# One-word loads of the experts' numbers for each tile, instead of one load for eight tiles

## The diff under test

The load of many words at the start of each group of eight tiles goes on all three engines. SyncE and VectorE load one word for each tile, right before they use it. TensorE loads two words for each tile behind the gate and up products: the number of the tile whose down product follows, and the number for the next step's gate and up products. In the first step of a group the latter is loaded once more, ahead of the gate and up products.

```diff
-        def load_many(engine, row, most):
-            return nc.values_load_multi_w_load_instructions(
+        def load_one(engine, row, most):
+            return nc.values_load(
                 row, engines=[engine], min_val=0, max_val=most,
...
+        def expert_of(engine, tile):
+            return load_one(engine, tab_row[0:1, 0, bass.ds(LAG + tile, 1)], E - 1)
...
 # SyncE
-                if r == 0:
-                    first_rows[:] = load_many(mybir.EngineType.SP, tab_row[0:1, 1, bass.ds(LAG + i, 8)], E * CAP - P)
                 if valid(i, 0):
+                    first_row = load_one(mybir.EngineType.SP, tab_row[0:1, 1, bass.ds(LAG + i, 1)], E * CAP - P)
...
-                    sp.dma_start(xg[:, r % XR, :], rows_d[bass.ds(first_rows[r], P), :]).then_inc(xg_landed[r % XR], 16)
+                    sp.dma_start(xg[:, r % XR, :], rows_d[bass.ds(first_row, P), :]).then_inc(xg_landed[r % XR], 16)
...
 # TensorE
-                if r == 0:
-                    experts_of[:] = load_many(mybir.EngineType.PE, tab_row[0:1, 0, bass.ds(i, 8 + LAG)], E - 1)
...
-                    e = experts_of[r + LAG - 1]
+                    e = expert_of(mybir.EngineType.PE, i - 1) if r == 0 else ahead[0]
...
                     mm.then_inc(tg_full, 1)
+                if valid(i, 3):
+                    e_down = expert_of(mybir.EngineType.PE, i - 3)
+                if valid(i, 0):
+                    ahead[:] = [expert_of(mybir.EngineType.PE, i)]
                 if valid(i, 2):
...
-                    e = experts_of[r + LAG - 3]
...
-                    pe.matmul(td_ps[:, q, :], hT[:, q, :], wd[:, bass.ds(e, 1), :], start=True, stop=True).then_inc(td_full, 1)
+                    pe.matmul(td_ps[:, q, :], hT[:, q, :], wd[:, bass.ds(e_down, 1), :], start=True, stop=True).then_inc(td_full, 1)
...
 # VectorE
-                if r == 0:
-                    of_tile[:] = load_many(mybir.EngineType.DVE, tab_row[0:1, 0, bass.ds(i, 8 + LAG)], E - 1)
...
-                    slot, x_slot, e = (r - 1) % YR, (r - 1) % XR, of_tile[r + LAG - 1]
+                    slot, x_slot, e = (r - 1) % YR, (r - 1) % XR, expert_of(mybir.EngineType.DVE, i - 1)
```

More of the change, by code:

```diff
@@ L1225, in valid @@
             return not isinstance(i, int) or (0 <= i - lag < NTILE)
-        def load_many(engine, row, most):
-            return nc.values_load_multi_w_load_instructions(
+        def load_one(engine, row, most):
+            return nc.values_load(
                 row, engines=[engine], min_val=0, max_val=most,
-                skip_runtime_bounds_check_because="the table is worked out from counts and its tiles end at the last")[1]
+                skip_runtime_bounds_check_because="the table is worked out from counts and its tiles end at the last")
+        def expert_of(engine, tile):
+            return load_one(engine, tab_row[0:1, 0, bass.ds(LAG + tile, 1)], E - 1)
         NC = 2
@@ L1256, in _ @@
                 sp.wait_ge(after.scattered[par], 16 * TS * TOPK * (NCH - 2) // 2 + 16)
-            first_rows = []
             def step(i, r):
-                if r == 0:
-                    first_rows[:] = load_many(mybir.EngineType.SP, tab_row[0:1, 1, bass.ds(LAG + i, 8)], E * CAP - P)
                 if valid(i, 0):
+                    first_row = load_one(mybir.EngineType.SP, tab_row[0:1, 1, bass.ds(LAG + i, 1)], E * CAP - P)
                     wait(sp, tx_full, i - XR + 1)
@@ L1342, in _ @@
             pe.wait_ge(tab_back, 1)
-            experts_of = []
+            ahead = []
             def step(i, r):
-                if r == 0:
-                    experts_of[:] = load_many(mybir.EngineType.PE, tab_row[0:1, 0, bass.ds(i, 8 + LAG)], E - 1)
                 if valid(i, 0):
@@ L1604, in _ @@
             ve.wait_ge(tab_back, 1)
-            of_tile = []
             def step(i, r):
-                if r == 0:
-                    of_tile[:] = load_many(mybir.EngineType.DVE, tab_row[0:1, 0, bass.ds(i, 8 + LAG)], E - 1)
                 if valid(i, 1):
-                    slot, x_slot, e = (r - 1) % YR, (r - 1) % XR, of_tile[r + LAG - 1]
+                    slot, x_slot, e = (r - 1) % YR, (r - 1) % XR, expert_of(mybir.EngineType.DVE, i - 1)
                     ve.wait_ge(xg_landed[x_slot], 16 * ((i - 1) // XR + 1) if isinstance(i, int)
```

## The program it belongs to

```python
# E = 32 experts, I = 128, H = 256, TOP_K = 6, T = 4096 tokens
routing_weights = softmax(x @ router_weight.T)
_, top_idx = top_k(routing_weights + e_score_bias, TOP_K)
gu = einsum('th,eih->tei', x, gate_up_proj)
gate, up = split(gu, 2)
y = einsum('tei,ehi->teh', silu(gate) * up, down_proj)
out = einsum('teh,te->th', y, combine) + shared_out     # combine: weights of the six chosen experts
```

## The kernel as it stood

| | |
|---|---|
| median of three runs | 1768.27 us |
| profiled execution | 1767.05 us, span 1765.2 us |
| tile loop | about 1233 to 1644 us of the span |
| TensorE, 1380 to 1640 us | busy 240.69 of 260.00 us, granted clock 1.00 |
| VectorE, same stretch | busy 149.53 us |
| ScalarE, same stretch | busy 95.60 us |
| GpSimd, same stretch | busy 138.96 us |

### Profiler output for the unedited kernel

How to read it: one execution, slowest core, us unless ns; L and a number is a source line. 1 busy time by engine, 2 the same in 40 slices (tenths; PEclk the granted TensorE clock), 3 DMA queues, 4 the chain that set the end, 5 groups by cost and what they waited for, 6 DMA issues and landing times. The chain is left out here.

```text
span 1765.2 us, 25431 instructions
## 1 busy us (share of the span) xinstructions
PE 1264.9 (72%) x5910; PEld 892.2 (51%) x5911; DVE 1443.5 (82%) x2748; ACT 880.7 (50%) x1750; POOL 1164.6 (66%) x772
## 2 busy tenths in 40 slices
PE   6557567667658567666765856655899999999995
PEld 2334344445435434443543544544677777777553
DVE  3899889999989999999999998983555555555487
ACT  4756556565665656656665654421333333333233
POOL 1746746669758858966985985956576555555664
PEclk9777788779679689878877967766999999999998
DMA  8112001103202302301310321517665555555685
GB/s 274 41 37 84 1 31 66 36 32 121 71 20 97 107 1 81 115 26 55 118 50 15 109 86 43 227 52 275 196 194 181 166 169 166 162 163 164 242 282 190
DMA packets 103880, 200.53 MB, mean 114 GB/s; under 512 B 16496, under 2 KB 63728, under 8 KB 102768
## 3 DMA queue, kind: packets, MB, share of 16 engines
q1 hardware_dynamic: 78544, 129.22, 23.5%
q0 software_dynamic: 21024, 66.09, 10.1%
q10 hardware_dynamic: 4224, 4.19, 0.7%
HBM read 124.74 MB, written 74.71 MB: 113 GB/s over the span
## 5 line engine op out<-in xcount | busy, mean ns | idle before, releaser
L937 POOL TENSOR_TENSOR dbu<-dtu,bb 128x1024 f32<-128x1024 f32 x256 | 603.7, 2359 | 268.2 <-DVE hc L1033 263.8
L1024 DVE TENSOR_TENSOR_SCAN h<-da_ps,carry,dbu 128x512 f32<-128x512 f32 x512 | 628.4, 1271 | 34.2 <-ACT da_ps L861 26.9
L861 ACT ACTIVATE da_ps<-early_room,a_neg 128x512 f32<-128x512 f32 x512 | 348.6, 681 | 324.9 <-DVE h L1024 323.4
L748 PE MATMUL cb_ps<-bc,sel 128*128 128x512 bf16 x256 | 117.8, 460 | 402.5 <-DVE hc L1033 402.3
L759 PE MATMUL y_ps<-identity,hc 128*128 128x128 f32 x2048 | 341.8, 323 | 0.0
L1473 POOL DMA_INDIRECT results<-g,place x224 | 214.7, 958 | 174.4 <-issue 104.9
L759 PEld LDWEIGHTS y_ps<-identity,hc 128*128 128x128 f32 x2048 | 306.8, 170 | 39.2 <-issue 24.5
L736 PE MATMUL px<-early_room 128*128 128x512 f32 x576 | 304.5, 660 | 13.4 <-DMA b_conv<-b_conv_d 6.9
L1033 DVE TENSOR_TENSOR hc<-h,cb_ps 128x1024 f32<-128x1024 f32 x256 | 308.7, 1206 | 5.8 <-PE cb_ps L748 2.1
L748 PEld LDWEIGHTS cb_ps<-bc,sel 128*128 128x128 bf16 x256 | 26.3, 103 | 515.1 <-DVE hc L1033 499.6
L1363 PE MATMUL ps<-early_room,gT 128*128 x896 | 234.9, 385 | 1.1 <-DVE gT L1626 0.9
(11 more groups left out here) (193 smaller groups left out, 1538.7 us busy)
## 6 DMA issues: line engine op xcount, KB each, us to landing
xg<-expert_rows SPq DMA_DIRECT2D x224, 160.0 KB
bb<-b_rows SPq DMA_DIRECT2D x128, 256.0 KB, 3.3
early_room<-results SPq DMA_DIRECT2D x32, 768.0 KB, 5.9
early_room<-guT_d SPq DMA_DIRECT2D x8, 1024.0 KB, 13.7
expert_rows<-pads POOLq DMA_DIRECT2D x2, 2560.0 KB, 10.5
early_room<-xT_d SPq DMA_DIRECT2D x8, 512.0 KB, 3.8
xr<-x_d SPq DMA_DIRECT2D x8, 512.0 KB, 5.1
x_rows<-x SPq DMA_DIRECT2D x8, 512.0 KB, 4.2
```

The lines of the kernel that those rows point to most:

```text
L748: pe.matmul(cb_ps[:], sel[:, NST + n:NST + n + 1].to_broadcast([4 * BC, P]), bc3[:, par, :], start=True, stop=True).then_inc(cb_full, 1)
L861: act.activation(da_ps[:, m, :], dt[par][:, mt, :], ACT.Exp, scale=a_neg[:, mt, n:n + 1]).then_inc(da_full, 1)
L937: pool.tensor_tensor(dbu[:, s % 2], dtu[:, MH * half:MH * (half + 1), :], bb[:, n, :].unsqueeze(1).to_broadcast([P, MH, CH]), ALU.mult).th ...
L1024: ve.tensor_tensor_scan(h[:, s % HR, m, :], da_ps[:, m, :], dbu[:, s % 2, m, :], carry[:, n, m0 + m:m0 + m + 1], ALU.mult, ALU.add).then_i ...
```

## On the chip

The kernel needs nearly the same time, 0.3% more.

The kernel takes 1772.93 us with the change (median, 1772.18 to 1774.71), against 1767.9 us before: the ratio is 1.003, with a 95% interval of 1.0021 to 1.0038. It is slower by 5 us, which is clear of the noise, and the same by the bound of 2%. The prediction was 1812 us. The time before is now the median of nine runs, of which the one at 2895.05 us was slow and is left out of the ratio.

What follows compares the result with a forecast made beforehand. The prediction took TensorE to bound the kernel where the change acts. From 1768 us it took 32 us for the removed hole and added 78 us for the new loads, 1814 us; it predicted 1812 us, range 1738 to 1950 us.

Steps and rivals of the forecast that it cites:

- TensorE bounds this part: In the chain of waits, eight tiles take 14.33 us, and only one piece of 1.06 to 1.13 us is without matmuls.
- the load's hole: TensorE's load of eleven words leaves it idle 1.13 us in each of 28 groups; removing this saves about 32 us.
- one word takes 0.3 us: Estimated price of a one-word load on TensorE, between 0.14 us (only by the word) and 1.5 us (size doesn't matter).
- the loads behind the products: Two one-word loads per tile behind the gate and up products: 0.35 us for each of 224 tiles, 78 us in all.
- a fixed backlog of 0.5 us: TensorE's work still queued behind the last gate and up product, about 0.5 us, set against 0.9 us for the loads.
- SyncE and VectorE add nothing: VectorE's load fits its 0.61 us wait for ScalarE, SyncE reads up to four tiles ahead; free unless loads exceed half a microsecond.
- The side: Chances for the whole kernel: faster by over 2% 0.06, within 2% 0.39, slower by over 2% 0.55.
- The upper end of the range: The whole kernel at 1950 us, said to correspond to a one-word load of 0.55 us.
- The way to the other side: TensorE's words cost 0.14 us each, both loads vanish behind the products, each group's hole goes: kernel at 1738 us.

## Looking back

### Why the prediction was right and wrong

**The main cause.** The change trades one stop of TensorE in eight tiles for register loads that its sequencer (the part that hands the engine its instructions) doesn't hide either, and gain and loss nearly cancel: 1772.93 us against 1767.9 us. With the change this sequencer sets the pace of the tile loop, where between the stops the matmuls did before. The kernel before stopped once in eight tiles for a load of eleven words (1.53 us), and a group of eight took 14.40 us where its matmuls need 13.02 us. With the change the stop is gone, but the sequencer has sixteen loads of 0.30 us in a group, each with its address and the gap behind it, and a group takes 14.69 us: 1.67 us above the matmuls instead of 1.38 us. Of these 1.67 us, 1.27 us are lost in the first two tiles of a group. Taking away eight of the sixteen loads brought the group to 13.25 us and the kernel from 1772.93 to 1737.28 us. Adding seven brought it to 17.94 us and 1861.85 us (a single timing). With the old load on TensorE and single words on SyncE and VectorE alone the kernel took 1767.33 us, the time before.

**That TensorE bounds this part, and that the load's hole goes: right.** The chain of waits of the kernel before has an idle piece of 1.06 to 1.13 us in each group, and after the change none of that size. The hole cost a little more than that piece: 14.40 - 13.02 = 1.38 us for a group, 39 us in all, against the 32 us of the prediction. A part of it stands behind the stop in the chain before the change: the first transposes take 0.43 us there and 0.22 us elsewhere.

```profile
1396.16 0.22 PE px L1354 x2
...
1398.92 0.43 PE px L1354 x2
```

**That one word takes 0.3 us: right, but the number was a guess.** The trace shows 0.302 us (median). The prediction chose it between 0.14 and 1.5 us because SyncE pays 1.88 us for only eight words, so that a fixed part is likely. That reason isn't borne out: SyncE loads one word in 0.27 us, so its 1.88 us are no sign of a high fixed part. The Trainium skill, "Runtime: NRT & Kernel Launch", section "Instruction fetch mechanics", puts the register load that is described there, which reads HBM, at about 200 ns for each register even in bulk. The loads of this case read SBUF and follow no such price: one word took 0.30 us, four words 0.34 us or 1.0 us and more, depending on where they began, and eleven 1.53 us. The measurements decide.

**That the loads behind the products cost 0.35 us for each tile, 78 us: wrong, and this is the term that failed.** It measured 1.67 / 8 = 0.21 us, 47 us in all. With both sizes as measured the sum is 1768 - 39 + 47 = 1776 us, against 1772.93 us; of what is left, 2.6 us are the first sixteen tiles, which got faster. The prediction added up 0.9 us for two loads, their addresses and a restart, and took off a fixed backlog of 0.5 us and a little more, the same for every tile. It read the backlog at one place of the kernel before (the row that it names ends at 1397.25 and not at 1397.09, which would make it 0.6 us). The loads were priced rightly at 0.30 us each, so the error lies in the rest, what the engine hides of them above all, and a loss alike for all tiles was the wrong form. What counts is the sequencer's whole work for a tile against the engine's. In steps 2 to 7 of a group a tile took 1.63 to 1.79 us, at most 0.16 us above the matmuls' 1.63 us. Only the first two steps, with three loads and the loop's branch in the first, lose more: 0.84 and 0.43 us by the medians. The prediction had no term for that third load and the branch; its sixteen loads in a group are the right number only because the last step has one fewer. The Trainium skill, "Advanced Engine Details and Errata", section "Sequencer and Instruction Queues", says that the sequencer queues an engine's instructions and carries out control instructions itself. The trace agrees: behind the loads of a group's first step the weight loads stood idle for 0.44 us, with no semaphore to wait for.

**That SyncE and VectorE add nothing: right.** Their 224 loads each took 0.27 and 0.305 us, and with them alone the ratio to the kernel before was 0.9998 (0.9989 to 1.0007).

**The side.** Slower by over 2% got a chance of 0.55 and within 2% one of 0.39, and the kernel came out slower by 0.3%. That it is slower at all hangs on 8 us between two terms of 39 and 47 us. The upper end of the range, 1950 us, doesn't follow from its own reason either: with a load of 0.55 us the prediction's sum gives 0.85 us for each tile and 1926 us. The way to the other side that the prediction named, a word for 0.14 us, did not happen.

**What stays open.** With the same program on TensorE, but SyncE and VectorE loading for eight tiles at once, the kernel took 1784.25 us instead of 1772.93 us; a load of one word in the fourth step of most groups took about 0.56 us there. Moving one load over the loop's branch, with a move between registers more, gave 1782.46 us, with a load of 0.6 to 0.7 us in the second step of most groups. What makes such a load long wasn't settled, and with it some 10 us of this kernel depend on something that no run isolates.

### What to carry to other kernels

When small instructions of the sequencer (register loads, addresses, waits, branches) are moved behind a busy engine, add up the sequencer's whole work for one tile and compare it with the engine's: what the engine's work covers was free here, only the rest was paid, and a backlog read at one place says little. One load that holds up the engine for 1.1 us in eight tiles and sixteen short ones that keep the sequencer just above the engine's pace can cost the same. Halving the sequencer's loads was worth 35.6 us here; moving one of them from the first tile of a group to the last won nothing, and the kernel took 9.5 us more. A load of several words isn't cheap by itself: one of four words in place of two of one made the kernel 65 us slower, since most began at no multiple of four.

### What the runs showed of the hardware

- A register load of one word from SBUF took 0.30 us on TensorE's sequencer (median; 0.295 to 0.752 us), 0.305 us on VectorE's and 0.27 us on SyncE's.
- Four neighbouring words took 0.34 us when they began at a multiple of four in the row, and 1.0 to 1.3 us when not. Eleven words that began at a multiple of eight took 1.53 us, and SyncE's eight words, which began 262 words behind such a multiple and so at no multiple of four, 1.88 us.
- A load whose value is never used was not in the compiled program: the trace has 448 loads on TensorE where the text of the program has 476, so the last step of each group had one load instead of two, and an edit meant to remove a load only moved it.
- A busy PE of the page grew by 35 us with the same matmuls, while the kernel took 5 us more. The starts of a fixed instruction in each tile showed the pace; the busy time did not.
